# Attention in a hybrid layer: splitting the negated maxima and normalising the heads on other engines

### What is the reference?

```python
def layer(x):                                # x: 2 x 2048 x 128
    x = x + attention(layernorm(x))          # 16 heads of 8, causal by chunks of 64 queries
    x = x + ffn(layernorm(x))                # 16 experts, one expert for each token
    x = x + scan_mixer(layernorm(x))
    return x + ffn(layernorm(x))

def chunked_attention(q, k, v, chunk_size, scale):
    ...
    scores = jnp.einsum('bhqd,bhkd->bhqk', qc, k) * scale
    scores = jnp.where(causal_mask[None, None], -jnp.inf, scores)
    p = jax.nn.softmax(scores - m, axis=-1)  # m: the row maxima
    oc = jnp.einsum('bhqk,bhkd->bhqd', p, v)
```

### What was edited?

GpSimd now makes the two bf16 parts of the negated maxima: an addition of zeros for the first part, and a subtraction for the second. The combined head is copied raw from PSUM to SBUF by ScalarE, behind the exponential of step 18; VectorE takes the reciprocal of the denominators from that copy, behind maxima tile 22, and GpSimd multiplies. The raw copy and the reciprocals have two buffers each. At the end of the last section and of the stage the same three steps follow each other for the last two heads.

```diff
-    FILLED, MADE = 2 * R + 2, 3 * R + 2
+    FILLED, MADE = 2 * R + 3, 3 * R + 3
     FIRST_MAXES = 12
+    TAKE, INVERT = 18, 22
...
-        inv = sb("inv", [P, NQ])
+        raw = [sb(f"raw{u}", [P, NQ, VW]) for u in range(2)]
+        inv = [sb(f"inv{u}", [P, NQ]) for u in range(2)]
+        no_max = sb("no_max", [P, NQ // 2])
...
         @block.gpsimd
...
+            def split_maxima(s, r, f):
+                half = neg_max_b[r][:, f]
+                pool.wait_ge(neg_max_done, s * 2 + (f + 1))
+                nc.gpsimd.tensor_tensor(half[:, 0, :], neg_max[r][:, f, :], no_max[:], ALU.add).then_inc(neg_max_split, 1)
+                pool.wait_ge(neg_max_split, s * 4 + (2 * f + 1))
+                nc.gpsimd.tensor_tensor(half[:, 1, :], neg_max[r][:, f, :], half[:, 0, :], ALU.subtract)\
+                  .then_inc(neg_max_split, 1)
+
+            def normalise(s, p):
+
+                pool.wait_ge(inv_done, s)
+                nc.gpsimd.tensor_tensor(c.A_out[:, :, bass.ds(s - 1, 1), :].rearrange("p i s d -> p i (s d)"),
+                                        raw[p][:, :, 0:HD], inv[p][:].unsqueeze(2).broadcast_to([P, NQ, HD]), ALU.mult)\
+                  .then_inc(normalised, 1)
+
             def section(s, j, r, p, exp, nxt):
                 if nxt:
...
+                    split_maxima(s + 1, (r + 1) % R, 0)
+
+                if exp and not (isinstance(s, int) and s == 0):
+                    normalise(s, p)
+                if nxt:
+                    split_maxima(s + 1, (r + 1) % R, 1)
 
             sections(pool, section)
+            normalise(NH, NH % 2)
+            pool.wait_ge(normalised, NH + 2)
 
         @block.vector
...
             def negate_maxima(s, r, f):
-                half = neg_max_b[r][:, f]
                 nc.vector.tensor_reduce(neg_max[r][:, f, :], chunk_max[r][:, f * NQ // 2:(f + 1) * NQ // 2, :],
-                                        axis=AX.X, op=ALU.max, negate=True).then_inc(neg_max_steps, 1)
-                dve.wait_ge(neg_max_steps, s * 6 + (3 * f + 1))
-                nc.vector.tensor_copy(half[:, 0, :], neg_max[r][:, f, :]).then_inc(neg_max_steps, 1)
-                dve.wait_ge(neg_max_steps, s * 6 + (3 * f + 2))
-                nc.vector.tensor_tensor(half[:, 1, :], neg_max[r][:, f, :], half[:, 0, :], ALU.subtract)\
-                  .then_inc(neg_max_steps, 1)
-
-            def normalise(s):
-
-                dve.wait_ge(combined, s * GP)
-                nc.vector.reciprocal(inv[:], comb3[:, :, HD]).then_inc(inv_done, 1)
-                dve.wait_ge(inv_done, s)
-                nc.vector.tensor_tensor(c.A_out[:, :, bass.ds(s - 1, 1), :].rearrange("p i s d -> p i (s d)"),
-                                        comb3[:, :, 0:HD], inv[:].unsqueeze(2).broadcast_to([P, NQ, HD]), ALU.mult)\
-                  .then_inc(misc_read, 1)
+                                        axis=AX.X, op=ALU.max, negate=True).then_inc(neg_max_done, 1)
+
+            def invert(p, read):
+
+                dve.wait_ge(misc_read, read + 1)
+                nc.vector.reciprocal(inv[p][:], raw[p][:, :, HD]).then_inc(inv_done, 1)
 
             def section(s, j, r, p, exp, nxt):
...
-                    if k == COMBINE_LAST[1] + 1 and exp and not first:
-                        normalise(s)
+                    if k == INVERT and exp and not first:
+                        invert(p, reads(s, "comb"))
...
         @block.scalar
...
+            def take_combined(s, p):
+                act.wait_ge(combined, s * GP)
+                act.wait_ge(normalised, s)
+                nc.scalar.activation(raw[p][:], comb3, ACT.Copy).then_inc(misc_read, 1)
 
             def section(s, j, r, p, exp, nxt):
...
                         nc.scalar.activation(dst, ps_s[(k + r) % R][:, q0:], ACT.Exp, scale=SCALE).then_inc(exp_done, 1)
+                        if k == TAKE and not first:
+                            take_combined(s, p)
                         if k == TURN_FIRST + 1 and nxt:
                             copy_rows(s + 1, *following(j, r), 0)
...
         @block.tensor
...
             def turn_rows(s, r, f):
-                pe.wait_ge(neg_max_steps, s * 6 + 3 * (f + 1))
+                pe.wait_ge(neg_max_split, s * 4 + 2 * (f + 1))
```

More of the change, by code:

```diff
@@ L425, in attend @@
         max_scored, max_reduced = sem("max_scored"), sem("max_reduced")
-        neg_max_steps = sem("neg_max_steps")
+        neg_max_done, neg_max_split = sem("neg_max_done"), sem("neg_max_split")
         rows_in_psum = sem("rows_in_psum")
         scored, exp_done, pv_done, o_copied = sem("scored"), sem("exp_done"), sem("pv_done"), sem("o_copied")
-        combined, inv_done = sem("combined"), sem("inv_done")
+        combined, inv_done, normalised = (sem(n) for n in ("combined", "inv_done", "normalised"))
         misc_read = sem("misc_read")
@@ L530, in _ @@
             n = 0
-            for t, value in [(t, 0.0) for t in Vp] + [(t, LEAST) for t in chunk_max] + [(probs0, 0.0), (ones_row, 1.0)]:
+            for t, value in [(t, 0.0) for t in Vp] + [(t, LEAST) for t in chunk_max] + [(probs0, 0.0), (ones_row, 1.0), (no_max, 0.0)]:
                 nc.gpsimd.memset(t[:], value).then_inc(made, 1)
@@ L609, in section @@
                 else:
-                    normalise(s)
+                    invert(p, reads(s, "comb", False))
             sections(dve, section)
-            normalise(NH)
-            dve.wait_ge(misc_read, reads(NH - 1, "end", False) + 1)
+            invert(NH % 2, reads(NH - 1, "end", False))
+            dve.wait_ge(inv_done, NH)
         @block.scalar
@@ L618, in _ @@
             act.preload_act_table_set("natural_log_exp_and_others")
+            act.sem_inc(normalised, 2)
             act.wait_ge(made, FILLED)
@@ L658, in _ @@
             copy_groups(NH - 1, GP - 1)
+            take_combined(NH, NH % 2)
         @block.tensor
```

### What did one profiled run look like?

How to read it: one execution, slowest core, us unless ns; L and a number is a source line. 1 busy time by engine, 2 the same in 40 slices (tenths; PEclk the granted TensorE clock), 3 DMA queues, 4 the chain that set the end, 5 groups by cost and what they waited for, 6 DMA issues and landing times. The chain is left out here.

```text
span 1790.0 us, 42283 instructions
## 1 busy us (share of the span) xinstructions
PE 1551.8 (87%) x13730; PEld 1008.8 (56%) x13730; DVE 1382.9 (77%) x2605; ACT 968.5 (54%) x2369; POOL 606.7 (34%) x416
## 2 busy tenths in 40 slices
PE   4499998998999999999973975899999999996376
PEld 3233333333333333333352874799999999996366
DVE  6799998998999899899654335588888888886522
ACT  4257886887887787788831325244444444442121
POOL 4600000000000000000015332788888888871624
PEclk9679999999999999999985996999999999997589
DMA  3321110011000110011063312011111222215340
GB/s 110 107 65 31 32 32 23 27 32 33 27 25 30 33 32 22 29 32 32 14 187 109 102 40 73 25 48 47 47 47 47 47 47 47 47 35 159 121 116 27
DMA packets 89477, 97.81 MB, mean 55 GB/s; under 512 B 12556, under 2 KB 74121, under 8 KB 89296
## 3 DMA queue, kind: packets, MB, share of 16 engines
q1 hardware_dynamic: 84176, 83.27, 16.5%
q0 software_dynamic: 5120, 12.26, 2.0%
HBM read 40.91 MB, written 31.85 MB: 41 GB/s over the span
## 5 line engine op out<-in xcount | busy, mean ns | idle before, releaser
L600 DVE TENSOR_REDUCE chunk_max<-ps_max 128x1 f32<-128x512 f32 (+3 forms) x1280 | 694.7, 603 | 65.9 <-PE ps_max L696 56.1
L647 ACT ACTIVATE probs<-ps_s 128x512 f32<-128x512 f32 (+3 forms) x1280 | 606.9, 533 | 177.4 <-PE ps_s L688 149.7
L1301 POOL TENSOR_TENSOR lane_products<-L,q 128x1024 f32<-128x1024 f32 x176 | 411.8, 2375 | 121.1 <-DMA L<-ident_rows 69.8
L669 PE MATMUL ps_s<-Qs,Ks 50*128 50x512 bf16 (+3 forms) x1280 | 377.2, 354 | 33.1 <-issue 14.2
L679 PE MATMUL ps_max<-Ks,Qs 48*128 48x512 bf16 (+3 forms) x1280 | 386.1, 361 | 13.8 <-POOL Vp L536 10.2
L742 PE MATMUL ps_o<-probs,Vp 128*32 128x512 f32 (+3 forms) x2560 | 344.1, 563 | 3.3 <-ACT probs L647 0.4
L669 PEld LDWEIGHTS ps_s<-Qs,Ks 50*128 50x128 bf16 x1280 | 113.9, 93 | 386.4 <-DVE chunk_max L600 326.8
L564 POOL COPY Vp<-V 128x128 f32 (+1 forms) x32 | 9.5, 300 | 740.8 <-PE ps_o L742 740.8
L1591 DVE TENSOR_TENSOR weighted<-exp_scores,psV_s 128x2048 f32<-128x2048 f32 x88 | 197.0, 2280 | 0.0
L1682 PE MATMUL psZT<-ident,weighted 128*128 128x128 f32 x1408 | 165.6, 273 | 1.8 <-DVE weighted L1591 1.8
L1682 PEld LDWEIGHTS psZT<-ident,weighted 128*128 128x128 f32 x1408 | 156.4, 140 | 2.0 <-DVE weighted L1591 2.0
(11 more groups left out here) (212 smaller groups left out, 2157.1 us busy)
## 6 DMA issues: line engine op xcount, KB each, us to landing
m_w<-in_L_ffn_w_dram SPq DMA_DIRECT2D x24, 512.0 KB, 7.0
dispatched<-blank SPq DMA_DIRECT2D x32, 258.0 KB, 3.0
m_d<-dispatched SPq DMA_DIRECT2D x14, 516.0 KB, 3.8
L<-q SPq DMA_DIRECT2D x16, 448.0 KB
Qs<-q_parts SPq DMA_DIRECT2D x192, 32.0 KB
Ks<-k_parts SPq DMA_DIRECT2D x192, 32.0 KB
L<-q SPq DMA_DIRECT2D x20, 192.0 KB
L<-q SPq DMA_DIRECT2D x28, 128.0 KB
```

The costliest lines, as they stand in the source:

```text
L600: nc.vector.tensor_reduce(out, scores[:, 0:w], axis=AX.X, op=ALU.max).then_inc(max_reduced, 1)
L647: nc.scalar.activation(dst, ps_s[(k + r) % R][:, q0:], ACT.Exp, scale=SCALE).then_inc(exp_done, 1)
L669: last = nc.tensor.matmul(ps_s[(k + r) % R][:, q0:], K[r][rows, kt * P:(kt + 1) * P], Q[r][rows, g * QW + q0:(g + 1) * QW], start=True, st ...
L1301: return nc.gpsimd.tensor_tensor(c.lane_products[ch % 2][:, l].rearrange("p (j m) d -> p j m d", m=LANES), c.L[ch][:, :, l * W_LANE:(l + 1 ...
```

### What were the times without the change?

| | |
|---|---|
| time, median of 3 | 1790.92 us (1790.68 to 1791.46) |
| the profiled execution | 1791.73 us, span 1790.0 us |
| granted TensorE clock, mean | 0.929 |
| TensorE matmul busy | 1551.8 us (87%) |
| VectorE busy | 1382.9 us (77%) |
| ScalarE busy | 968.5 us (54%) |
| GpSimd busy | 606.7 us (34%) |
| from 90 to 750 us (attention): TensorE / VectorE / ScalarE / GpSimd busy | 622.40 / 601.71 / 510.49 / 7.82 us of 660 |

### What happened to the run time?

The edit hardly moved the run time (-0.49%).

| | before | after |
|---|---|---|
| time, median of 16 runs each | 1786.62 us | 1778.01 us |
| ratio | | 0.9951 (95%: 0.9939 to 0.9962) |
| span of the profiled execution | 1790.0 us | 1775.4 us |
| VectorE busy, whole span | 1382.9 us | 1349.3 us |
| GpSimd busy, whole span | 606.7 us | 645.2 us |

The kernel became 8.6 us faster, by 0.49% (0.38 to 0.61%). VectorE lost 33.6 us of work, four times as much. The two profiled executions differ by more than the medians (14.6 us), and of that 3.8 us lie outside the attention, in code that didn't change; what follows is therefore read from the attention alone, from the first maxima reduction to the last: 804.5 us before, 793.7 us after.

What follows compares the result with a forecast made beforehand. VectorE was taken to pace the attention, TensorE close behind; 0.95 - 0.3 - 0.2, near 0.5 us a head, times 31, about 15 us less, gave 1776 us, between 1761 and 1792.

Steps and rivals of the forecast that it cites:

- VectorE paces, with TensorE close behind: Attention: VectorE sets the pace, idle 3.0 us in 64 us before its reductions; its short idles are waits for TensorE's tiles.
- The first negation: Between tiles 11 and 12: cast and subtraction leave VectorE, saving about 0.3 us a head.
- The second negation: At the head's end: TensorE's transpose already waits, so VectorE gains nothing; rows come 0.2 us later, the head loses 0.2.
- The normalisation: Between tiles 17 and 18: the broadcast product leaves VectorE, 0.29 us a head; the reciprocal (0.25) moves behind tile 22.
- ScalarE's raw copy: Behind exponential 18: about 0.3 us, off the path by ScalarE's load, but TensorE's transpose at tile 20 waits perhaps 0.1 us.
- its savings of 0.6 and 0.29 us: VectorE, each head: 0.6 us from two negations, 0.29 from the broadcast product; given together as about 0.95 us.
- its slower rival: GpSimd pair 0.5 us longer, tile-20 transpose held 0.5 us: net 0.2 us a head lost, about 1797 us; chance of slower 0.12.

### Why the time fell, and by less than forecast

The forecast was 1776 us, 15 us less, from 0.5 us a head; measured were 8.6 us (1786.62 to 1778.01 us, ratio 0.9951, 0.9939 to 0.9962). A usual head carries 0.174 us of that, 5.4 us over 31 heads, and the start of the stage 3.9 us once. **The main cause of the gain in the heads is that the product that normalises a head, and the wait for its reciprocal, left the place between two maxima reductions. The gain is smaller than forecast because the split of the negated maxima, the other part of the change, saved nothing in a usual head: TensorE fills the next tile no sooner.** With the normalisation alone moved the kernel took 0.9967 (0.9949 to 0.9986) of the time before and a usual head was 0.284 us shorter; with the split of the maxima alone moved it took 1.0009 (0.9993 to 1.0025), and a usual head was 0.153 us longer.

In what follows the 40 maxima tiles of a head count from 0; the first negation stands behind tile 11, the second behind tile 39. Intervals run from the start of one tile's reduction to the start of the next, medians over the heads.

- **That VectorE paces, with TensorE close behind: right only in part.** The forecast put VectorE's idle times down to tiles that TensorE had not filled yet. After the change these idle times grew from 3.0 to 5.7 us in 64 us, while a reduction of 128x512 kept its length (680 and 682 ns). But stretches of a head already ran at TensorE's pace: from the filling of tile 11 to that of tile 15 it took 2.51 us in every kernel, and with nothing moved but TensorE's order behind the second negation the old kernel's head became 0.317 us shorter.
- **The first negation, forecast to give 0.3 us a head: wrong, it gave nothing.** This is the step that failed. The sum took the cast and the subtraction after tile 11 for free VectorE time. From tile 11 to tile 12 it took 0.872 us before and 0.872 us after: where the two operations stood, VectorE now waits 0.36 us for tile 12. With the first two combine matmuls moved two steps later the wait went from tile 12 to tile 15 and the head stayed 24.3 us long.
- **The second negation, forecast to give nothing and lose 0.2 us: right.** VectorE is 0.426 us earlier (0.869 to 0.443 us), and tile 3 comes 0.577 us later after tile 2 (0.466 to 1.043), a loss of 0.151 us. The transpose starts 0.80 us after the negating reduction in place of 0.64 us (medians of the heads), 0.15 us more, and the loss is just that: from the second negation to tile 3 the time runs over the handover and TensorE's queue, not over VectorE. With the four products put ahead of the transpose, 0.513 us of the head went away, and the kernel took 0.9855 (0.9827 to 0.9883) of the time before.
- **The normalisation, forecast to give 0.29 us for the product, with the reciprocal moved where TensorE is late anyway: near in size, by terms that the forecast didn't have.** From tile 17 to tile 18 it took 0.596 us less, the product and the reciprocal with its handover; 0.230 us came back before tile 19, which TensorE fills no sooner, and 0.017 us at the reciprocal's new place. That leaves 0.35 us.
- **ScalarE's raw copy, forecast to hold the transpose at step 20 by 0.1 us: it did, and it cost the tiles nothing.** The copy takes 0.33 us. The transpose starts 5.17 us after the first negating reduction with the copy on ScalarE and 5.05 us without it (medians), but the intervals from tile 19 to tile 22 are unchanged to 0.01 us.
- **The start of the stage was not in the forecast.** Before, one cast of 128x8 elements took 2.69 us there, while GpSimd added 128x4096 elements for 8.80 us. The change takes the cast off VectorE and wins most of the 3.9 us with it. The same 4.0 us came with the split alone, and not with the normalisation alone (0.5 us). In the three kernels that kept the cast on VectorE it ended 0.46 us after GpSimd's addition each time, also where it started 0.11 us later beside it and took 2.58 us; so its end hangs on the addition's. The Trainium skill ("SBUF — State Buffer", section "SBUF: two separate sides") says that a GpSimd operation and a VectorE operation that takes the port pair the two engines share, by a two-port mode or by two SBUF inputs, lock each other out for a whole instruction. The measured ends agree with that; no run here moved GpSimd's addition to test it.

In one sum: 0.35 us a head from the normalisation, 0 from the first negation, -0.15 us from the second, -0.02 us from smaller shifts, times 31, is 5 to 6 us, and 3.9 us at the start.

That 1778 us lies so near to the forecast 1776 us is in part luck. The heads gave a third of what was forecast; the start of the stage, which the forecast didn't have, gave 3.9 us, and the kernel before took 1786.62 us in 16 runs, 4.3 us less than the 1790.92 us that the forecast started from. The forecast's sum also doesn't come out as written: its savings of 0.6 and 0.29 us are 0.89 us and not 0.95, what is left of 0.95 is 0.45 us or 14 us in all, and the 0.1 us of the raw copy was never taken off; with all its own terms it is 0.29 us a head, 9 us. In the same way its slower rival, half a microsecond more at each of two places, would by that sum be about 0.5 us a head slower, not 0.2.

What stays open is small: in the two traces the heads at which the program's loop turns are together 2 us shorter after the change (17.4 us of extra time in place of 19.4), and single traces of the other kernels scatter between 16.2 and 22.4 us there.

### What carries over to other kernels?

Work taken off the busiest engine counts only where that engine, and not the next one in the ring of buffers, ends the stretch; look at each place, at what the engine does right behind it, and ask whether the tile that follows is already there. A handover to another engine takes no busy time of the engine that is relieved, but it sits in the queue of whoever waits for it, with all the work behind it: put independent work ahead of the wait (here four products ahead of a transpose, which took the changed kernel from 0.9951 to 0.9855 of the time before). The Trainium skill ("Perfetto Trace Analysis", section "Identifying the Most-Contended Engine") says to optimise the engine with the highest occupancy first, and not to judge TensorE by its matmul busy share. By that rule VectorE comes first here: from 90 to 750 us it was busy 91%, and TensorE 94% with matmuls but 34% with weight loads. This case agrees with it only in part: taking 33.6 us of work off VectorE gave 8.6 us, and TensorE's order alone, with nothing moved, gave 0.9961 (0.9946 to 0.9975) of the time before.

### What did the runs show of the hardware?

- GpSimd took 200 ns for an addition or subtraction of 128x8 elements, VectorE 166 to 170 ns. From the start of VectorE's reduction to the start of the transpose it was 0.64 us with all three operations on VectorE and 0.80 us with two of them on GpSimd.
- The broadcast product of 128x128 elements took 406 ns on GpSimd from SBUF and 292 ns on VectorE from PSUM; the reciprocal of 128x16 took 246 ns from PSUM and 244 ns from SBUF.
- A VectorE cast of 128x8 elements beside a long GpSimd addition took 2.69 us in place of 0.17 us, while the maxima reductions from PSUM beside the same addition kept their lengths (kernel before, at the same time):

```profile
77.14 1.68 DVE L600 TENSOR_REDUCE chunk_max<-ps_max 128x1 f32<-128x512 f32 x4 [10.66 <-PE ps_max L696]
78.99 4.07 DVE L600 TENSOR_REDUCE chunk_max<-ps_max 128x1 f32<-128x512 f32 x8 [0.17 <-PE ps_max L679]
```
